# Row vectors through TensorE, joined gamma loads and one k^T v product in a two-layer conditioned block

## The diff under test

1. Bias rows (q, proj, out, fc2, the gamma part of ada, and the linear layer's) are joined into one row `rows`, loaded once to one partition. TensorE spreads what must stand on many partitions, by a product with a row of ones. The first row of the q, v, k weights is taken from the weights' own array.
2. The gammas are stored in the order sequence, kind, tile, in two DMAs; a gain or gate load is one DMA for both sequences.
3. v is copied into blocks, `[tokens, chunk, sequence, channels]`, with zeros where a token is of the other sequence, so that k^T v of both sequences is one product of 128 rows and 256 columns for each chunk. The zeros are set once in each of three buffers.

```diff
+_ROWS = tuple(itertools.accumulate((0, C, C, C, C, 2 * C, 3 * C)))
+Q_BIAS, PROJ_B, OUT_B, FC2_B, ADA_B, QVK3_B = (slice(a, b) for a, b in zip(_ROWS, _ROWS[1:]))
 # SyncE and ScalarE, loads
-            load(sp, bias_full[:], row(late_rows[0]), biases_here)
-            load(sp, b_ada_row[:], row(ada_b[0:2 * C], B), ada_gamma_here)
-            load(sp, first_rows[:], row(qvk3_row[0]), qvk3_here)
-            load(sp, biases3[:], row(late_rows[1]), qvk3_here)
+            load(sp, first_rows[:], qvk3_w[0:1, 0].to_broadcast([P, 3 * C]), qvk3_here)
-            load(act, m.b_qk[:, 0:C], row(q_bias), m.qk_bias_here)
+            load(act, rows_sb[:], rows, rows_here)
-            sp.dma_start(m.gammas, gamma_rows[:]).then_inc(m.gammas_stored, 16)
+            for i in range(2):
+                sp.dma_start(m.gammas[:, i].rearrange("s (n c) -> n s c", c=C), gamma_rows[:, i * C:(i + 1) * C]
+                             ).then_inc(m.gammas_stored, 16)
 # TensorE, setup
+        def spread(to, columns, stop=True):
+            return pe.matmul(to, ones_row[:, 0:to.shape[0]], rows_sb[:, columns], start=True, stop=stop)
+        def q_bias(t):                       # place 0
+            pe.wait_ge(rows_here, 16)
+            pe.wait_ge(m.consts_made, 1)
+            spread(ps_q_bias, Q_BIAS).then_inc(products, 1)
         def gammas(t):                       # place 6
-            pe.wait_ge(ada_gamma_here, 16 * 2)
+            pe.wait_ge(ada_gamma_here, 16)
+            spread(ps_gamma[0:B, :], ADA_B, stop=False)
...
-        def carry_v_bias(t):
+        def biases(t):                       # place 4
             pe.wait_ge(columns_made, 1)
             pe.wait_ge(proj_here, 16)
+            spread(ps_biases[:, C:2 * C], OUT_B)
+            spread(ps_fc2_b, FC2_B)
+            spread(ps_biases[:, 0:C], PROJ_B, stop=False)
...
 # VectorE, setup
+        def place_q_bias(t):
+            dve.wait_ge(products, Q_BIASES)
+            dve.tensor_copy(m.b_qk[:, 0:C], ps_q_bias).then_inc(m.qk_bias_made, 1)
         def split_biases(t):
-            dve.tensor_tensor(bias_full[:, 0:C], bias_full[:, 0:C], ps_v_bias[:, 0:C], ALU.add).then_inc(m.v_bias_read, 1)
-            dve.tensor_copy(bias_high[:], bias_full[:]).then_inc(biases_split, 1)
-            dve.tensor_tensor(bias_rest[:], bias_full[:], bias_high[:], ALU.subtract).then_inc(biases_split, 1)
+            parts = ((slice(0, 2 * C), ps_biases), (slice(2 * C, 3 * C), ps_fc2_b))
+            for cols, full in parts:
+                dve.tensor_copy(bias_high[:, cols], full).then_inc(m.biases_split, 1)
+            for i, (cols, full) in enumerate(parts):
+                dve.tensor_tensor(bias_rest[:, cols], full, bias_high[:, cols], ALU.subtract).then_inc(m.biases_split, 1)
 # gain and gate loads (attention; feed-forward and linear layer alike)
-            for s in range(SEQ):
-                source = gamma1[s:s + 1, t.n - 1:t.n + 1, 0:C]
-                sp.dma_start(gain[s * L:(s + 1) * L, t.n % 4 - 1:t.n % 4 + 1, :], source.to_broadcast([L, 2, C])
-                             ).then_inc(gain_here[(t.n // 2) % 2], 16)
+            sp.dma_start(gain[:, t.n % 4 - 1:t.n % 4 + 1].rearrange("p t c -> p (t c)"),
+                         over_tokens(m.gammas[:, 0, (t.n - 1) * C:(t.n + 1) * C])).then_inc(gain_here[(t.n // 2) % 2], 16)
+def over_tokens(rows):
+    return rows[:, None].to_broadcast([SEQ, L, rows.shape[1]])
 # linear layer
+        def zero_v(t):                       # GpSimd, places 61.1, 61.2, 61.3
+            pool.wait_ge(m.w_qvk3_made, NC_)
+            pool.wait_ge(m.norm3_folded, 10)
+            pool.memset(v[t.n][:], 0.0).then_inc(v_zeroed, 1)
         # ScalarE, v_copy
-            act.activation(v[t.slot(3)][:], ps_qv[:, C:2 * C], ACT.Copy).then_inc(v_made, 1)
+            after(act, v_zeroed, 3 * (t.n == 0))
+            for s in range(SEQ):
+                own = slice(s * L, (s + 1) * L)
+                last = act.activation(v[t.slot(3)][own, :, s], ps_qv[own, C:2 * C].rearrange(by_chunk, c=NC_), ACT.Copy)
+            last.then_inc(v_made, 1)
         # TensorE
-        def k_v(t, s, signal):               # k_v_first for s = 0, k_v_second for s = 1
-            for c in range(NC_):
-                last = pe.matmul(ps_kv[:, c, s], k_t[t.slot(2)][own, chans], v[t.slot(3)][own, chans], start=True, stop=True)
+        def k_v(t):                          # at the places of k_v_first
+            for c in range(NC_):
+                last = pe.matmul(ps_kv[:, c].rearrange("p s l -> p (s l)"), k_t[t.slot(2)][:, c * P:(c + 1) * P],
+                                 v[t.slot(3)][:, c].rearrange("p s l -> p (s l)"), start=True, stop=True)
```

More of the change, by code:

```diff
@@ L111, with condition_kernel @@
 PROJ_PARTS, FC1_PARTS, FC2_PARTS = 1, 1 + FC_PARTS, 1 + 2 * FC_PARTS
-CONSTS = 9
-def condition_kernel(nc, x, cond, cond_columns, columns, qkv_w, q_bias, proj_w, ada_w, ada_b, fc1_w, fc2_w, qvk3_w, emb_w,
-                     out_w, late_rows, qvk3_row, out):
+CONSTS = 10
+def condition_kernel(nc, x, cond, cond_columns, columns, rows, qkv_w, proj_w, ada_w, fc1_w, fc2_w, qvk3_w, emb_w, out_w, out):
     with ExitStack() as ctx:
@@ L122, in condition_kernel @@
         with ExitStack() as setup_only:
-            s = setup_layer(nc, ctx, setup_only, m, a, x, cond_columns, columns, qkv_w, q_bias, proj_w, ada_w, ada_b,
-                            fc1_w, fc2_w, qvk3_w, emb_w, out_w, late_rows, qvk3_row)
+            s = setup_layer(nc, ctx, setup_only, m, a, x, cond_columns, columns, rows, qkv_w, proj_w, ada_w, fc1_w, fc2_w,
+                            qvk3_w, emb_w, out_w)
         f = feed_forward_layer(nc, ctx, m, a)
@@ L166, in __init__ @@
             sb(n, [P, NC_, B], F32) for n in ("scale1", "shift1", "scale2", "shift2", "scale3", "shift3"))
-        self.gammas = nc.dram_tensor("gammas", [B, 2 * C], F32, kind="Internal").ap()
+        self.gammas = nc.dram_tensor("gammas", [SEQ, 2, TILES * C], F32, kind="Internal").ap()
         self.w_qkv = sb("w_qkv", [P, 2, NC_, 3 * C], BF16)
@@ L213, in __init__ @@
         self.v_cleared = sem("v_cleared")
-        self.qk_bias_here = sem("qk_bias_here")
+        self.qk_bias_made = sem("qk_bias_made")
         self.head_consts_made = sem("head_consts_made")
@@ L225, in __init__, with setup_layer @@
         self.w_out3_here = sem("w_out3_here")
-        self.v_bias_read = sem("v_bias_read")
+        self.biases_split = sem("biases_split")
         self.norm3_folded = sem("norm3_folded")
         self.cond_t_made = sem("cond_t_made")
-def setup_layer(nc, ctx, setup_only, m, a, x, cond_columns, columns, qkv_w, q_bias, proj_w, ada_w, ada_b,
-                fc1_w, fc2_w, qvk3_w, emb_w, out_w, late_rows, qvk3_row):
+def setup_layer(nc, ctx, setup_only, m, a, x, cond_columns, columns, rows, qkv_w, proj_w, ada_w, fc1_w, fc2_w,
+                qvk3_w, emb_w, out_w):
     def sb(name, shape, dt=F32):
@@ L247, in setup_layer @@
     gamma_rows = sb("gamma_rows", [B, 2 * C])
-    b_ada_row = sb("b_ada_row", [B, 2 * C])
     b_scale1 = sb("b_scale1", [P, NC_])
@@ L262, in setup_layer @@
     b_v_wide = sb_early("b_v_wide", [P, NC_, P])
-    bias_full = sb_early("bias_full", [P, 3 * C])
     bias_rest = sb_early("bias_rest", [P, 3 * C])
@@ L269, in setup_layer @@
     qvk3_full = sb_early("qvk3_full", [P, NC_, 3 * C])
-    biases3 = sb_early("biases3", [P, 3 * C])
+    biases3 = sb_early("biases3", [1, 3 * C])
     first_rows = sb_early("first_rows", [P, 3 * C])
     b_norm3_wide = sb_early("b_norm3_wide", [P, NC_, P])
+    rows_sb = sb_early("rows", [1, _ROWS[-1]])
+    ones_row = sb_early("ones_row", [1, P])
     ps_mod = m.ps_s[:, 1].rearrange("p h q -> p (h q)")
-    ps_gamma, ps_emb, ps_v_bias = m.ps_o[:, 0], m.ps_o[:, 1], m.ps_qkt
+    ps_gamma, ps_emb = m.ps_o[:, 0], m.ps_o[:, 1]
+    ps_biases, ps_fc2_b, ps_q_bias = m.ps_qkt, m.ps_o[:, 1, C:2 * C], m.ps_s[:, 0].rearrange("p h q -> p (h q)")[:, 0:C]
     cond_here = sem("cond_here")
@@ L282, in setup_layer @@
     emb_here = sem("emb_here")
-    biases_here = sem("biases_here")
+    rows_here = sem("rows_here")
     qkv_here = [sem(f"qkv_here{i}") for i in range(NC_)]
@@ L293, in setup_layer @@
     products = sem("products")
-    SCALE1, V_BIAS, GAMMAS, SCALE2, EMBEDDING, NORM3 = range(1, 7)
+    Q_BIASES, SCALE1, BIASES, GAMMAS, SCALE2, EMBEDDING, NORM3 = range(1, 8)
     QKV_HIGH, PROJ_HIGH, FC1_HIGH, FC2_HIGH, QVK3_HIGH = range(2, 7)
-    biases_split = sem("biases_split")
     exp_done = sem("exp_done")
@@ L303, in setup_layer @@
     gammas_made = sem("gammas_made")
-    def row(v, rows=P):
-        return v[None, :].to_broadcast([rows, v.shape[0]])
     def load(eng, to, source, signal):
@@ L363, in begin @@
             act.preload_act_table_set("natural_log_exp_and_others")
-            act.wait_ge(ada1_here, 16)
-            load(act, m.b_qk[:, 0:C], row(q_bias), m.qk_bias_here)
         def heads(t):
@@ L401, in constants @@
         def constants(t):
```

(116 more changed lines are left out.)

## The program it belongs to

```python
# layer 0
ada = silu(cond) @ ada_w.T + ada_b
gamma1, gamma2, scale1, scale2, shift1, shift2 = [ada.reshape(B, 1, 6, C)[:, :, i] for i in range(6)]
x1 = ln(x) * (scale1 + 1) + shift1
q, k, v = heads(x1 @ mat_qkv_w.T + concat(q_bias, 0, v_bias))
o = softmax(l2norm(q) * exp(min(scale_mul, log 100)) @ l2norm(k)^T) @ v
x = x + (o @ proj_w.T + proj_b) * gamma1
x2 = ln(x) * (scale2 + 1) + shift2
x = x + (gelu(x2 @ fc1_w.T + fc1_b) @ fc2_w.T + fc2_b) * gamma2
# layer 1
xn = ln(x) * norm_g + norm_b
q, k, v = heads(xn @ Wq + bq), heads(xn @ Wk + bk), heads(xn @ Wv + bv)
q, k = softmax(q, channels of a head), softmax(k, tokens)
y = q @ (k^T v)                                    # per sequence and head
scale, shift = split(silu(cond) @ emb_W + emb_b)
h = ln(y) * sn_g + sn_b, then * (1 + scale) + shift
x = x + cond * (silu(h) @ out_W + out_b)
```

## Baseline

| | before |
|---|---|
| time, median of 3 | 196.66 us (195.97 to 198.39) |
| time of the profiled execution | 198.01 us |
| its span on the slowest core (core 4) | 196.3 us |
| spans of the 8 cores | 190.5 to 196.3 us |
| busy: PE, DVE, POOL, ACT | 158.6, 145.2, 103.9, 98.4 us |
| DMA moved | 17.49 MB in 24,693 packets |
| of it, broadcasts of rows that the change drops | 384 + 384 + 128 + 32 KB |
| chain that ended last, by engine | PE 46%, DVE 13%, DMA 10%, issue 9%, SPq 8%, POOL 7%, ACT 5% |

### Its profile

How to read it: one execution, slowest core, us unless ns; L and a number is a source line. 1 busy time by engine, 2 the same in 40 slices (tenths; PEclk the granted TensorE clock), 3 DMA queues, 4 the chain that set the end, 5 groups by cost and what they waited for, 6 DMA issues and landing times.

```text
span 196.3 us, 4237 instructions; the slowest of 8 cores (190.5 to 196.3 us)
## 1 busy us (share of the span) xinstructions
PE 158.6 (81%) x1437; PEld 119.9 (61%) x1448; DVE 145.2 (74%) x368; ACT 98.4 (50%) x241; POOL 103.9 (53%) x148
## 2 busy tenths in 40 slices
PE   0083859959897874999799999999999989897952
PEld 0072206735665654788689788778787866675731
DVE  2169957998889798493868978884797479878770
ACT  5052184253678490669707743875575544533210
POOL 8122843767555985542634636654373372555462
PEclk9999978786999999699999999999999999999997
DMA  5999996376653545642002004000000000030221
GB/s 39 179 320 195 298 289 231 83 179 141 162 169 67 127 106 133 128 98 57 3 0 53 3 21 117 25 3 0 3 0 0 3 0 2 2 105 5 85 75 57
DMA packets 24693, 17.49 MB, mean 89 GB/s; under 512 B 14528, under 2 KB 22336, under 8 KB 24416
## 3 DMA queue, kind: packets, MB, share of 16 engines
q1 hardware_dynamic: 21808, 14.71, 29.3%
q10 hardware_dynamic: 2864, 2.51, 5.4%
HBM read 11.87 MB, written 1.08 MB: 66 GB/s over the span
## 4 chain that ended last, share of the span: by engine, by line
PE 46%; DVE 13%; DMA 10%; issue 9%; SPq 8%; POOL 7%; ACT 5%; POOLq 0%; DVEq 0%; ACTq 0%
DMA s_b_ada_row<-in_ada_b 8%; PE ps_qk L1381 8%; SPq L309 5%; PE ps_s L1784 4%; PE ps_x L1747 4%; PE ps_qk L1365 4%; PE ps_qkt L1365 3%; PE ps_s L1715 3%; PE ps_qk L1015 2%; PE ps_v L956 2%; DVE f_h_split L1440 2%; SPq L786 2%; PE ps_o L1796 2%; PE ps_o L485 2%; DVE s_qvk_full L628 2%
## 5 line engine op out<-in xcount | busy, mean ns | idle before, releaser
L1381 PE MATMUL ps_qk<-w_fc,f_h_split 128*128 128x256 bf16 x192 | 22.0, 273 | 0.0
L1381 PEld LDWEIGHTS ps_qk<-w_fc,f_h_split 128*128 128x128 bf16 x192 | 18.8, 98 | 2.1
L1287 POOL TENSOR_TENSOR f_h_split<-f_h,f_h_split 128x256 bf16<-128x256 f32 x16 | 13.2, 829 | 9.6 <-DVE f_h_split L1440 9.6
L1015 PE MATMUL ps_qk<-w_qkv,a_x_split 128*128 128x512 bf16 x44 | 13.0, 435 | 5.0 <-DVE a_norms L1061 2.1
L477 PE MATMUL ps_s<-s_cond_t,s_w_ada 128*128 128x16 f32 x32 | 5.4, 316 | 10.1 <-DMA s_w_ada<-in_ada_w 10.1
L1015 PEld LDWEIGHTS ps_qk<-w_qkv,a_x_split 128*128 128x128 bf16 x48 | 4.6, 105 | 12.4 <-issue 5.6
L1365 PE MATMUL ps_qk<-f_x_split,w_fc 128*128 128x256 bf16 x96 | 11.8, 273 | 0.2 <-ACT f_h L1324 0.2
L1747 PE MATMUL ps_x<-l_v,l_k_t 64*128 64x128 f32 x64 | 11.3, 297 | 0.6 <-DVE l_kv L1877 0.5
L1365 PE MATMUL ps_qkt<-f_x_split,w_fc 128*128 128x256 bf16 x96 | 11.8, 272 | 0.0
L477 PEld LDWEIGHTS ps_s<-s_cond_t,s_w_ada 128*128 128x128 f32 x32 | 5.4, 261 | 10.0 <-issue 10.0
L832 POOL TENSOR_TENSOR a_x_t<-a_x_t,shift 128x256 f32<-128x256 f32 x8 | 4.9, 614 | 11.6 <-DVE a_x_t L1078 11.6
(11 more groups left out here) (178 smaller groups left out, 476.2 us busy)
## 6 DMA issues: line engine op xcount, KB each, us to landing
s_fc_full<-in_fc_w SPq DMA_DIRECT2D x2, 1024.0 KB, 12.2
s_w_ada<-in_ada_w SPq DMA_DIRECT2D x3, 512.0 KB, 12.4
a_k_stack<-a_qk_t SPq DMA_DIRECT2D x24, 64.0 KB, 2.1
a_q_stack<-a_qk_t SPq DMA_DIRECT2D x12, 128.0 KB, 2.3
a_v_pairs<-a_v SPq DMA_DIRECT2D x16, 68.0 KB, 2.1
a_gain<-gammas SPq DMA_DIRECT2D x8, 128.0 KB, 3.0
f_gain<-gammas SPq DMA_DIRECT2D x8, 128.0 KB, 3.1
l_gate<-in_cond ACTq DMA_DIRECT2D x16, 64.0 KB, 2.8
```

What stands on the lines that cost most here:

```text
L1015: last = pe.matmul(ps_qk[:, :], x1_split[a][:, xs, c, :], m.w_qkv[:, ws, c, 0:2 * C], start=(i == 0 and c == 0), stop=(i == 2 and c == NC_ ...
L1287: pool.tensor_tensor(h_split[t.slot(2)][:, LO, 2 * pair + 1], h[pair % 2][:, 1], h_split[t.slot(2)][:, HI, 2 * pair + 1], ALU.subtract).th ...
L1381: last = pe.matmul(ps_y[:, i], h_split[a][:, hs, f, i * P:(i + 1) * P], m.w_fc2[:, ws, f], start=False, stop=(f == F_CHUNKS - 1 and k == 2))
```

## Timing with the edit

Change in run time: +7.9%.

The changed kernel takes 213.45 us against 197.52 us (medians of all runs): 1.079 times as long, 95% interval 1.064 to 1.093. It is slower by some 16 us.

What follows compares the result with a forecast made beforehand. It took a chain shared by TensorE, VectorE, ScalarE and GpSimd, with SyncE's queue in attention, as the bound: +1.5 - 1.2 - 2.2 + 0.8 + 0.4 = -0.7 us, some more for emptier queues, so 195.4 us, between 191.5 and 199.0.

Steps and rivals of the forecast that it cites:

- a joined load is one issue less: Attention, SyncE's queue: each joined load removes one issue of about 0.6 us; two such issues counted, 1.2 us gained.
- its way to 200.8 us: Strongest way to slower: unabsorbed spreads before the first tile, v copies lengthening every tile's chain; slower by over 2%: 0.14.
- the front: Before tile 1: added spreads against 2.3 us of wait removed; start about 2 us later, perhaps 1.5 us in the end.
- The three spreads: Ahead of the proj bias product on TensorE: 256 columns each, six fp32 matmul passes, 2.9 us.
- extra spread: Ada row on TensorE: two more passes of 512 columns, 1.7 us at the gamma product's 3.34 us for four.
- the linear layer: k^T v at 0.87 us instead of 1.28 us a tile; v copies 0.38 us more a tile; memsets 1.9 us.
- the k^T v saving: Linear layer, TensorE: 0.41 us a tile, 3.3 us in all; some two thirds on the chain, 2.2 us gained.
- v copies and memsets: ScalarE's v copies in two halves, 0.8 us lost on the chain; GpSimd's three memsets, 0.4 us counted of 1.9.
- its term for the joined loads: Attention, SyncE's queue: two issues of about 0.6 us fewer on the chain, 1.2 us gained.

## Review

### Why the prediction was wrong

**The main cause.** The joined gain loads run on two of the 16 DMA engines, and SyncE issues what stands behind them late. With this part of the change alone (joined gain and gate loads, and the order of the gammas that goes with them) the kernel before took 211.9 to 214.5 us, 1.085 times its time, and the whole change 1.079 times. With only the gain loads split by sequence again, the changed kernel took 197.9 to 199.9 us; split by tile instead, into as many DMAs of as many bytes but with the two sequences still outermost, 213.6 to 214.5 us. While the joined loads were under way the DMA share was 0.13 of 16 engines, 2.1, at 51 GB/s; the kernel before had 0.78 and 193 GB/s between 40 and 44 us, with its own gain loads under way. Three loads of 256 KB need 15.4 us so. Nothing waited for the gains themselves. But behind them on SyncE stood the nine DMAs that stack q and k of the first two tiles; issuing these took 16.3 us instead of 6.0. TensorE waits 8.6 us for the last of them, and all compute engines stand empty from 57 to 61 us. The Trainium skill's page "DMA: Bandwidth & Descriptors", in "Rules for kernel authors", says that an outermost dimension smaller than 16, such as a leading broadcast over c copies, confines the whole DMA to at most c engines, and to put the 128 partitions or another multiple of 16 outermost. The trace agrees, with c = 2 and 2.1 engines busy.

**The step that failed: a joined load is one issue less.** The prediction counted two issues of 0.6 us that left SyncE's chain, 1.2 us gained, and took the transfer itself as unchanged. The issues did get fewer, and one took 0.54 us in the median, though the third took 2.81. But the price of a transfer lay in its dimensions, which the diff shows: 64 tokens outermost before, 2 sequences after. This term was not 1.2 us gained but some 16 us lost. The prediction also named the wrong danger: its way to 200.8 us went through TensorE's spreads and the v copies.

**Missed in size: the front.** The prediction had the first product of tile 1 about 2 us later. The three spreads ahead of it (products of rows with a row of ones) took 2.85 us, for which 2.9 were foreseen. But the gamma product took 1.89 us instead of 3.34, and its extra spread 1.03 us, for which 1.7 were foreseen. The granted clock goes with this: in the 3.30 us from 26.70 it was 0.55 on average before, so mostly at the lower of its two levels (1.2 and 2.4 GHz), after 2.30 us in which TensorE had been busy for 0.02 us; in the same stretch after it was 1.00, with TensorE busy throughout. In the changed kernel tile 1 started 1.1 us later than before; with the gain loads split, which leaves the front as it is, at 29.46 us, 0.6 us earlier than before. The two profiles of the same front differ by 1.7 us, so they do not tell the size or the sign of what is left. The rows of the slow stretch were priced into a stretch that the change itself kept at full clock.

**Right as prices: the linear layer.** Four passes of k^T v took 0.86 to 0.87 us in three of their four places on the chain and 1.10 in the fourth, for which 0.87 were foreseen, in place of 1.28 a tile. The v copies took 0.378 us twice for 0.383 once, as foreseen, and the memsets 1.58 us for 1.9.

**Not shown: that the new k^T v shortens the whole.** The prediction counted 2.2 us of the k^T v saving as gained on the chain, against 1.5 us lost at the front and 1.2 us on v copies and memsets: 0.5 us slower without its term for the joined loads. With the gain loads split the rest of the change measures 1.015 times the kernel before (0.9996 to 1.030), and with the gate loads split as well 1.024 (1.015 to 1.033): no gain, and rather a small loss. In the profile with the gain loads split the first residual of attention came at 65.5 us instead of 67.0, but the last one of the linear layer at 192.8 instead of 192.5. VectorE's waits for a copied v were 4.9 us in all, 2.7 before. What took back the 3.3 us that TensorE saves was not tried apart and stays open. So do the some 3 us that the profile of the changed kernel loses after 78 us beyond the first 11; they too are gone with the gain loads split.

### What to carry to other kernels

Two DMAs with 64 rows outermost were far better here than one with two groups outermost: before joining loads, look at the outermost dimension of the pattern, and after it at the DMA share while the load is under way. Here the slow loads cost nothing where their data was used; they cost through what stood behind them on the same engine's list of issues, so look there too. A price taken from a row holds at the clock of that row; a change that fills the wait before it can change the clock, as from 0.55 to 1.00 here.

### What the runs showed of the hardware

A load with two sequences outermost kept 2.1 of 16 DMA engines busy, at 51 GB/s for loads of 256 KB and 43 GB/s for loads of 128 KB. Transfers behind it on SyncE were delayed although some 14 engines were idle: issuing two of them took SyncE 7.73 us, and 10.82 with the joined loads alone in the kernel before, instead of 1.30. An activation over 64 partitions took 378 ns, over 128 partitions 383 ns: half the partitions were no cheaper. The eight fp32 passes of the spreads, beside eight that were there, filled a wait: over the gamma product the granted clock was 1.00 where it had been 0.55, and tile 1 started 1.1 us later than before in one profile and 0.6 us earlier in another.
